# A transformer block on one core: the norms' small sums moved to VectorE, the gate's exponentials kept in PSUM, and the experts' low half made on VectorE from PSUM with the gate in three rounded passes

## The chip, the cores and the metric

The kernel is one program on one core of a Trainium2 chip. Its metric is the device time of one execution in microseconds (us). A core has five engines that run side by side, each in the order of its own list: TensorE (PE in the profile, with its weight loads as PEld), VectorE (DVE), ScalarE (ACT), GpSimd (POOL) and SyncE (SP), which here issues transfers only. They wait for one another through semaphores. TensorE writes to PSUM, which has eight banks of 128x512 numbers; VectorE and ScalarE read and write both PSUM and SBUF.

## What is computed

The inputs are four sequences of 512 tokens with 128 features, and a context of 77 tokens with 96 features for each. Two blocks follow one another:

```
x = x + cross_attention(context, layernorm(x), mask)    # queries, and 512 + 77 keys; 2 heads of 64
l2 = layernorm(x)
gates = softmax(l2 @ Wg + bg)                            # 8 experts
out = x + sum over the 2 largest gates e of gates[e] * (l2 @ W[e] + b[e])
```

The attention normalizes each head's queries and keys by their root mean square and takes its keys from the context and from the sequence itself. The experts are computed densely: all 8 outputs of a token are made, and a weight `w` of zero removes the 6 that were not chosen.

## The kernel before

Each of TensorE, VectorE, ScalarE and GpSimd walks a list written out by hand (TENSOR, VECTOR, SCALAR, GPSIMD at the top of the file). An entry is a job's name, a part, and a number in it; TensorE's entries also name the PSUM banks that the job writes. A job first waits for the semaphores of its inputs, and on TensorE `free` waits until the bank's last user has been read (RELEASED says which semaphore tells that). The front (xT, q, k, v, ssk, qT) goes through five parts, two for the first sequence and one for each other; the rear (score, value, den, proj, l2T, gate, low, high) goes through four, one for each sequence p, with four tiles of 128 tokens in each.

The first layer norm: VectorE takes mean and variance (`stats1`), GpSimd negates the mean, adds the floor to the variance, raises it to -1/2 and multiplies (`rstd1`), ScalarE applies it (`apply1`), and TensorE transposes (`xT`). TensorE starts with 14 `warm` transposes of the identity, which GpSimd makes in `ident`, and then transposes the weights; ScalarE copies them (`weights`, L491) before its first `apply1`. `rq` and `rk` are the root mean squares' reciprocals, `QH`/`QL` and `KH`/`KL` the rounded high part of a number and the rest, so that a product of two such pairs takes three passes in the rounded type (`three`, L896 to L900).

The rear for one sequence: `score` (three passes), `exp` on ScalarE, `value`, the sums over the keys on GpSimd and VectorE (`e01`, `e23`, `esum`), `den`, `proj`, and `x2` on VectorE. Then `stats2`, `rstd2` on GpSimd (L441 to L444), `apply2`, and the transpose `l2T`. ScalarE copies the transpose twice, into `l2T` in full and `l2H` rounded (L637); GpSimd subtracts them to make `l2L` (L453). `gate` multiplies the full `l2T` with the full `Wg0` (L1111); VectorE finds the two largest (`logits`), ScalarE exponentiates (`gexp`), and VectorE makes `w` (`top`, L852 to L857). For each tile TensorE computes experts 0 to 3 in `low` and 4 to 7 in `high`, three passes each with 512 columns. ScalarE scales the low half by `w` (L654) and GpSimd adds it up (`pair`, L466 and L467); VectorE multiplies and adds the high half to `x2` (`high`, L876, two tiles for each entry); GpSimd adds the two halves (`res`, L475), and SyncE stores two tiles at a time.

Of the kernel before, what the change touches and what calls it, by code (L numbers as in the profile page):

```python
# [5 lines left out]
ALU = mybir.AluOpType  # L6
# [26 lines left out]
    q 3 0 2   k 3 0 3   value 0 3 -   value 0 4 -   value 1 0 4   value 1 1 -   score 1 2 71   score 1 3 53
    score 1 4 20   ssk 3 0 6   xT 4 0 1   qT 3 0 7   value 1 2 -   value 1 3 -   value 1 4 -   q 4 0 6   k 4 0 3
    den 0 0 5   score 2 0 02   proj 0 0 14   score 2 1 75   ssk 4 0 3   denT 0 0 0   v 4 0 2   qT 4 0 6
    value 2 0 3   value 2 1 -   proj 1 0 57   score 2 2 20   score 2 3 14   den 1 0 6   score 2 4 02
    value 2 2 -   value 2 3 -   value 2 4 -   denT 1 0 1   score 3 0 40   l2T 0 0 2   den 2 0 6   score 3 1 30
# [21 lines left out]
    exp 1 1   k 3 0   apply1 4 0   v 3 0   oT 0 0   exp 1 2   exp 1 3   exp 1 4   lnT 4 0   QH 3 0   oT 1 0
    qsq 4 0   k 4 0   dens 0 0   exp 2 0   exp 2 1   v 4 0   QH 4 0   exp 2 2   exp 2 3   exp 2 4   dens 1 0  # L60
    apply2 0 0   oT 2 0   exp 3 0   l2T 0 0   exp 3 1   dens 2 0   exp 3 2   exp 3 3   gexp 0 0   exp 3 4
    apply2 1 0   oT 3 0   l2T 1 0   low 0 0   low 0 1   dens 3 0   gexp 1 0   apply2 2 0   low 0 2   low 0 3
    low 1 0   low 1 1   low 1 2   l2T 2 0   apply2 3 0   low 1 3   gexp 2 0   l2T 3 0   low 2 0   low 2 1
# [4 lines left out]
    xbo 0 0   rstd1 3 0   rq 2 0   ctx_rk 0 0   rk 2 0   shifted 0 0   e01 0 0   rstd1 4 0   rq 3 0   e01 1 0
    e23 0 0   rk 3 0   e23 1 0   rq 4 0   xbo 1 0   rk 4 0   e01 2 0   xbo 2 0   rstd2 0 0   e23 2 0   xbo 3 0
    rstd2 1 0   e01 3 0   e23 3 0   l2L 0 0   l2L 1 0   rstd2 2 0   pair 0 0   pair 0 1   rstd2 3 0   res 0 0  # L70
    pair 1 0   l2L 2 0   res 0 1   pair 1 1   res 1 0   l2L 3 0   pair 2 0   res 1 1   pair 2 1   res 2 0
# [1088 lines left out]
```

## Time and profile before

| | |
|---|---|
| time, median of 3 runs | 111.68 us (111.6 to 111.75) |
| profiled execution: its own time | 111.59 us |
| its span, first to last instruction | 109.7 us |
| busy: TensorE, ScalarE, GpSimd, VectorE | 99.9, 83.1, 88.1, 70.3 us |
| granted TensorE clock, mean | 0.977 |

The time is 1.9 us longer than the span. A busy share counts the whole span, so an engine can be the one that everything waits for in one stage and idle in another. In a timeline each line has start, duration, engine, line of the kernel, operation, output <- inputs and a count; the difference between two starts tells what an instruction costs on its engine better than its duration does, since the durations of neighbours overlap.

### The profile page before, as it was taken

What the parts mean: (1) busy time and instruction counts of PE and PEld (TensorE: products, weight loads), DVE (VectorE), ACT (ScalarE), POOL (GpSimd) and SP (SyncE); (2) the same over time, 40 slices, a digit from 0 to 9 for tenths busy, and PEclk for the clock granted to TensorE, in tenths of its full rate; (3) what the DMA queues carried; (4) which work ended last, traced back from release to release, by engine and by line L of the source; (5) the groups of instructions that cost most, each with busy time, mean ns of one, the idle gap of its engine ahead of it and who ended that gap; (6) DMA issues with size and microseconds to landing.
All of it is one profiled execution on the core that took longest, in us unless ns stands there. A gap on an engine that the chain in (4) does not pass through costs nothing.

```text
span 109.7 us, 2319 instructions
## 1 busy us (share of the span) xinstructions
PE 99.9 (91%) x677; PEld 69.0 (63%) x677; DVE 70.3 (64%) x302; ACT 83.1 (76%) x194; POOL 88.1 (80%) x105
## 2 busy tenths in 40 slices
PE   4989999999999999999999999999999979999300
PEld 4969898853752765585743577356887868778100
DVE  0469887402564052559602957997887899999950
ACT  0499898999889995695199899849699971997400
POOL 4478799999999997579967079948939999899992
PEclk9999999999999999999999999999999999999955
DMA  2824965000000000000000000000000101101112
GB/s 92 232 45 137 250 173 72 0 0 3 2 6 0 0 0 0 0 0 9 0 0 0 6 0 0 0 0 3 3 6 0 46 2 48 48 6 51 48 48 96
DMA packets 6679, 3.92 MB, mean 36 GB/s; under 512 B 2314, under 2 KB 6282, under 8 KB 6667
## 3 DMA queue, kind: packets, MB, share of 16 engines
q1 hardware_dynamic: 5835, 3.41, 11.5%
q10 hardware_dynamic: 832, 0.36, 1.2%
q8 instruction: 6, 0.10, 0.4%
q14 instruction: 6, 0.05, 0.2%
HBM read 2.72 MB, written 1.05 MB: 34 GB/s over the span
## 4 chain that ended last, share of the span: by engine, by line
PE 62%; POOL 11%; DVE 11%; issue 6%; ACT 6%; POOLq 1%; ACTq 0%
PE PS L1052 17%; PE PS L1031 15%; DVE part L876 6%; PE PS L948 4%; PE PS L966 3%; PE PS L976 3%; PE PS L907 3%; PE PS L957 3%; DVE acc L876 3%; POOL l2L L453 3%; PE PS L1092 3%; POOL pair L466 2%; POOL x L475 2%; POOL rstd L443 2%; PE PS L985 2%
## 5 line engine op out<-in xcount | busy, mean ns | idle before, releaser
L596 ACT ACTIVATE probs<-PS,shift,rk 128x512 f32<-128x512 f32 x32 | 22.6, 781 | 4.3 <-PE PS L1031 4.1
L654 ACT ACTIVATE scaled<-PS,w 128x128 f32<-128x128 f32 x64 | 17.5, 396 | 3.5 <-PE PS L900 2.7
L1052 PE MATMUL PS<-probs,V_sb 128*64 128x512 f32 x64 | 15.4, 603 | 0.0
L898 PE MATMUL PS<-WeH,l2H 128*128 128x512 f32 x32 | 13.1, 410 | 0.6 <-issue 0.6
L466 POOL TENSOR_TENSOR pair<-scaled 128x512 f32<-128x512 f32 x8 | 10.3, 1283 | 3.0 <-ACT scaled L654 2.2
L899 PE MATMUL PS<-WeL,l2H 128*128 128x512 f32 x32 | 12.6, 395 | 0.0
L900 PE MATMUL PS<-WeH,l2L 128*128 128x512 f32 x32 | 12.6, 395 | 0.0
L423 POOL TENSOR_TENSOR e<-probs,probs 128x1024 f32<-128x1024 f32 x4 | 9.5, 2365 | 0.9 <-ACT probs L596 0.9
L414 POOL TENSOR_TENSOR esum<-probs,probs 128x1024 f32<-128x1024 f32 x4 | 9.5, 2378 | 0.0
L876 DVE SCALAR_TENSOR_TENSOR part<-PS,w,part 128x128 f32<-128x128 f32 x32 | 8.9, 339 | 0.0
L435 POOL TENSOR_TENSOR xbo<-x_sb,bo_b 128x512 f32<-128x512 f32 x4 | 5.5, 1378 | 4.1 <-DVE x L816 4.1
L797 DVE TENSOR_TENSOR esum<-esum,e 128x1024 f32<-128x1024 f32 x4 | 4.9, 1214 | 6.0 <-POOL e L423 6.0
L1052 PEld LDWEIGHTS PS<-probs,V_sb 128*64 128x64 f32 x64 | 4.0, 136 | 7.3 <-issue 6.2
L395 POOL TENSOR_TENSOR rk<-msk,half 128x8 f32<-128x8 f32 (+1 forms) x5 | 6.9, 1390 | 1.2 <-DVE msk L744 1.2
L907 PE MATMUL PS<-ident 128*128 128x128 f32 x30 | 6.1, 353 | 1.5 <-POOL ident L359 1.5
L623 ACT ACTIVATE l<-x,nm,rstd 128x127 f32<-128x127 f32 x16 | 6.7, 506 | 1.0 <-POOL nm L444 1.0
L1031 PE MATMUL PS<-QH,KH 64*128 64x512 f32 x32 | 7.3, 443 | 0.1
L389 POOL TENSOR_TENSOR rq<-msq,half 128x8 f32<-128x8 f32 (+1 forms) x5 | 7.0, 1400 | 0.4
L898 PEld LDWEIGHTS PS<-WeH,l2H 128*128 128x128 f32 x32 | 6.0, 188 | 2.0 <-issue 0.8
L453 POOL TENSOR_TENSOR l2L<-l2T,l2H 128x512 fp32r<-128x512 f32 x4 | 5.6, 1392 | 1.8 <-ACT l2H L637 1.8
L900 PEld LDWEIGHTS PS<-WeH,l2L 128*128 128x128 f32 x32 | 6.0, 188 | 1.5
L899 PEld LDWEIGHTS PS<-WeL,l2H 128*128 128x128 f32 x32 | 6.0, 188 | 1.2
(145 smaller groups left out, 260.2 us busy)
## 6 DMA issues: line engine op xcount, KB each, us to landing
out_dram<-x SPq DMA_DIRECT2D x8, 128.0 KB, 1.7
x_sb<-in_x_dram SPq DMA_DIRECT2D x3, 256.0 KB, 3.9
We_sb<-in_L_ffn_W_dram SPq DMA_DIRECT2D x1, 512.0 KB, 5.5
We_end<-in_L_ffn_W_dram SPq DMA_DIRECT2D x1, 512.0 KB, 9.1
x_sb<-in_x_dram SPq DMA_DIRECT2D x2, 128.0 KB, 2.5
Wlkv_sb<-in_L_xattn_Wlkv_dram ACTq DMA_DIRECT2D x1, 128.0 KB, 3.0
ctx_sb<-in_ctx_dram SPq DMA_DIRECT2D x1, 115.5 KB
Wkv_sb<-in_L_xattn_Wkv_dram ACTq DMA_DIRECT2D x1, 96.0 KB, 2.8
```

The source lines that it names most:

```text
L414: pool.tensor_tensor(esum[p % 2][:, :, s], probs[p % 2][0][:, :, s], probs[p % 2][1][:, :, s], ALU.add).then_inc(e01_made, 1)
L423: pool.tensor_tensor(e23[:, :, s], probs[p % 2][2][:, :, s], probs[p % 2][3][:, :, s], ALU.add).then_inc(e23_made, 1)
L466: step(pool.tensor_tensor(pair[:], scaled[m % 2][:, :, 0:EH // 2], scaled[m % 2][:, :, EH // 2:EH], ALU.add))
L596: act.activation(probs[p % 2][n][:, h, s], ps[:, s], ACT.Exp, bias=shift[:, 0:1], scale=rk[:, b, n, h:h + 1]).then_inc(probs_made, 1)
L654: last = act.activation(scaled[m // 2 % 2][:, m % 2, e], ps[:, e], ACT.Copy, scale=w[:, m, e:e + 1])
L876: last = dve.scalar_tensor_tensor(dst, bank("high", p, 2 * n + k)[:, e * C:(e + 1) * C], w[:, m, EH + e:EH + e + 1], src, ALU.mult, ALU.add)
L898: pe.matmul(dst, lH, rH, start=True, stop=False)
L899: pe.matmul(dst, lH, rL, start=False, stop=False)
L900: return pe.matmul(dst, lL, rH, start=False, stop=True)
L907: pe.transpose(bank("warm", p, n)[:, 0:P], ident[:], ident[:])
L1031: last = pe.matmul(bank("score", p, n, h)[0:P if n < T else M, 0:(e - a) * P], k, queries[r, b % 2, a * P:e * P], start=(step == 0), stop= ...
L1052: last = pe.matmul(bank("value", p, 0)[h * D:(h + 1) * D, s], v, pr, start=(n == 0), stop=(n == KT - 1))
```

## The change

The negated mean and the floored variance are made on VectorE, by small reductions over a padded place that holds the floor (`floors_made`); the root mean square's floor likewise, with the division by 64 moved into ScalarE's square. ScalarE copies only `l2H`; VectorE makes `l2L` straight from the transpose in PSUM, which keeps its bank until then. `Wg0` is split into `WgH` and `WgL` (in `split`), and `gate` uses `three`. The exponentials and the chosen ones lie behind the gate's logits in its PSUM bank (`gate_part`), which stays held until `w` is made. A factor of `rstd1`'s floor went into a scaled `ln_gain` for `lnT`. GpSimd fills its constants (`blanks`, four fills more) ahead of `ident`. All four lists are reordered: among others all four `high 0` come before `den 2`.

```diff
-    warm 0 14 7   weights 0 0 0   warm 1 2 7   weights2 0 0 1   warm 2 4 7   xT 0 0 2   warm 3 6 7   xT 1 0 3
-    warm 4 1 7   k 0 0 4   q 0 0 5   k 1 0 6   q 1 0 7   ctxT 0 0 0   v 0 0 1   v 1 0 2   maskT 0 0 3   ssk 0 0 4
...
-    score 3 2 41   score 3 3 57   gate 0 0 2   denT 2 0 0   score 3 4 36   proj 2 0 14   value 3 0 2
-    value 3 1 -   value 3 2 -   value 3 3 -   value 3 4 -   l2T 1 0 5   low 0 0 7   low 0 1 3   gate 1 0 6
-    den 3 0 0   proj 3 0 14   denT 3 0 2   low 0 2 5   low 0 3 7   low 1 0 3   l2T 2 0 0   low 1 1 6   low 1 2 5
-    high 0 0 1   high 0 1 2   high 0 2 4   high 0 3 7   low 1 3 3   high 1 0 6   high 1 1 5   gate 2 0 1
-    high 1 2 2   high 1 3 0   l2T 3 0 4   low 2 0 7   gate 3 0 3   low 2 1 1   low 2 2 4   low 2 3 5   high 2 0 6
-    high 2 1 7   low 3 0 3   high 2 2 1   high 2 3 4   high 3 0 0   low 3 1 2   low 3 2 5   low 3 3 3
-    high 3 1 6   high 3 2 7   high 3 3 2
...
+    warm 0 14 7   weights 0 0 0   warm 1 2 7   weights2 0 0 1   warm 2 4 7   xT 0 0 2   warm 3 2 7   xT 1 0 3
+    warm 4 4 7   k 0 0 4   q 0 0 5   k 1 0 6   q 1 0 7   ctxT 0 0 0   ssk 0 0 1   ssk 1 0 2   v 0 0 3
...
+    score 3 2 27   score 3 3 34   high 0 0 5   high 0 1 0   high 0 2 1   high 0 3 2   den 2 0 7   score 3 4 34
+    value 2 4 -   value 3 0 0   value 3 1 -   denT 2 0 5   proj 2 0 12   den 3 0 3   value 3 2 -   value 3 3 -
+    value 3 4 -   denT 3 0 4   l2T 1 0 7   proj 3 0 63   low 0 0 1   gate 1 0 2   low 0 1 5   low 0 2 0
+    low 0 3 7   l2T 2 0 1   high 1 0 3   high 1 1 4   low 1 0 6   low 1 1 5   low 1 2 0   low 1 3 7   gate 2 0 2
+    high 1 2 1   l2T 3 0 6   high 1 3 3   high 2 0 4   high 2 1 5   low 2 0 0   low 2 1 7   low 2 2 1   low 2 3 3
+    gate 3 0 2   low 3 0 6   low 3 1 0   high 2 2 7   high 2 3 4   low 3 2 5   low 3 3 1   high 3 0 3
+    high 3 1 2   high 3 2 6   high 3 3 4
 """
...
-    qn 4 0   msk 4 0   x2 0 0   stats2 0 0   QL 4 0   esum 2 0   x2 1 0   stats2 1 0   logits 0 0   x2 2 0
-    top 0 0   stats2 2 0   esum 3 0   logits 1 0   top 1 0   x2 3 0   stats2 3 0   high 0 0   high 0 1
-    logits 2 0   high 1 0   top 2 0   logits 3 0   high 1 1   top 3 0   high 2 0   high 2 1   high 3 0   high 3 1
...
+    qn 3 0   kL 4 0   ssq 4 0   msk 4 0   QL 3 0   qn 4 0   x2 1 0   QL 4 0   l2L 0 0   stats2 1 0   logits 0 0
+    top 0 0   esum 2 0   high 0 0   high 0 1   esum 3 0   x2 2 0   stats2 2 0   l2L 1 0   x2 3 0   logits 1 0
+    stats2 3 0   top 1 0   l2L 2 0   high 1 0   logits 2 0   high 1 1   top 2 0   l2L 3 0   high 2 0   logits 3 0
+    top 3 0   high 2 1   high 3 0   high 3 1
...
-    ident 0 0   blanks 0 0   rstd1 0 0   rstd1 1 0   ctx_rstd 0 0   rstd1 2 0   rq 0 0   rk 0 0   rq 1 0   rk 1 0
...
+    blanks 0 0   ident 0 0   rstd1 0 0   rstd1 1 0   ctx_rstd 0 0   rstd1 2 0   rq 0 0   rq 1 0   rk 0 0   rk 1 0
...
+    e23 2 0   e01 3 0   e23 3 0   rstd2 2 0   pair 0 0   res 0 0   rstd2 3 0   pair 0 1   res 0 1   pair 1 0
+    res 1 0   pair 1 1   res 1 1   pair 2 0   res 2 0   pair 2 1   res 2 1   pair 3 0   pair 3 1   res 3 0
+    res 3 1
...
 
+        def gate_part(p, n):
+
+            tiles = REAR[p][2] - REAR[p][1]
+            return bank("gate", p, 0)[:, n * T * E:n * T * E + tiles * E].rearrange("p (t e) -> p t e", e=E)
...
-            "l2T": lambda p, n: (l2T_made, p + 1),
-            "gate": lambda p, n: (lgs_made, p + 1),
+            "l2T": lambda p, n: (l2L_made, p + 1),
+            "gate": lambda p, n: (w_made, p + 1),
...
             def blanks_(p, n):
+                for sums, floor in ((cmv[:, :, 2:3], LN_EPS), (mv1[:, :, :, 2:3], LN_EPS * LN_EPS / (1.0 + LN_EPS)),
+                                    (ssq[:, :, :, :, 1:2], RMS_EPS * RMS_EPS), (mv2[:, :, :, 2:3], LN_EPS)):
+                    pool.memset(sums, floor).then_inc(floors_made, 1)
...
                 b, a, e = FRONT[p]
                 pool.wait_ge(mv1_made, p + 1)
-                pool.tensor_scalar(nmean1[:, b, a:e], mv1[:, b, a:e, 0], -1.0, None, ALU.mult)
                 pool.wait_ge(half_made, 1)
-                step(pool.tensor_scalar(var1[:, b, a:e], mv1[:, b, a:e, 1], 1.0 + LN_EPS, LN_EPS * LN_EPS, ALU.mult, ALU.add))
                 step(pool.tensor_tensor(rstd1[:, b, a:e], var1[:, b, a:e], half[:, 0:e - a], ALU.pow))
                 pool.tensor_tensor(nm1[:, b, a:e], nmean1[:, b, a:e], rstd1[:, b, a:e], ALU.mult).then_inc(rstd1_made, 1)
...
-                step(pool.tensor_scalar(msq[:, b, a:e], ssq[:, b, a:e], 1.0 / D, RMS_EPS * RMS_EPS, ALU.mult, ALU.max))
...
-            def l2L_(p, n):
...
-                pool.tensor_tensor(l2L[:, b % 2, a * P:e * P], l2T[:, b % 2, a * P:e * P],
-                                   l2H[:, b % 2, a * P:e * P].bitcast(F32), ALU.subtract).then_inc(l2L_made, 1)
...
-            def l2T_(p, n):
+            def l2H_(p, n):
                 b, a, e = REAR[p]
                 act.wait_ge(l2T_done, p + 1)
                 if b >= 2:
-
                     act.wait_ge(gate_done, through(REAR, b - 2, T))
-                    act.wait_ge(l2L_made, through(REAR, b - 2, T))
                     act.wait_ge(low_done, T * (b - 1))
                     act.wait_ge(high_done, T * (b - 1))
-                for dst in (l2T, l2H):
-                    last = act.copy(dst[:, b % 2, a * P:e * P], bank("l2T", p, 0)[:, 0:(e - a) * P])
-                last.then_inc(l2T_made, 1)
+                act.copy(l2H[:, b % 2, a * P:e * P], bank("l2T", p, 0)[:, 0:(e - a) * P]).then_inc(l2H_made, 1)
 
...
             def gexp_(p, n):
                 b, a, e = REAR[p]
                 act.wait_ge(lgs_made, p + 1)
-                act.activation(eg[:, b * T + a:b * T + e], lgs[:, b * T + a:b * T + e], ACT.Exp).then_inc(eg_made, 1)
+                act.activation(gate_part(p, 1), lgs[:, b * T + a:b * T + e], ACT.Exp).then_inc(eg_made, 1)
...
-                    last = dve.bn_aggr(mv1[:, b, t], stat1[:, b, t])
-                last.then_inc(mv1_made, 1)
+                    last = dve.bn_aggr(mv1[:, b, t, 0:2], stat1[:, b, t])
+                dve.wait_ge(dve_step, step(last))
+                dve.wait_ge(floors_made, 2)
+                dve.tensor_reduce(nmean1[:, b, a:e], mv1[:, b, a:e, 0:1], AX.X, ALU.max, negate=True)
+                dve.tensor_reduce(var1[:, b, a:e], mv1[:, b, a:e, 1:3], AX.X, ALU.add).then_inc(mv1_made, 1)
...
-                dve.tensor_reduce(ssq[:, b, a:e], qsq[:, b % 2, a:e].rearrange("p t (h d) -> p t h d", d=D), AX.X,
-                                  ALU.add).then_inc(ssq_made, 1)
+                dve.wait_ge(floors_made, 3)
+                dve.wait_ge(dve_step, step(dve.tensor_reduce(ssq[:, b, a:e, :, 0], qsq[:, b % 2, a:e].rearrange("p t (h d) -> p t h d", d=D),
+                                                             AX.X, ALU.add)))
+                dve.tensor_reduce(msq[:, b, a:e], ssq[:, b, a:e], AX.X, ALU.max).then_inc(ssq_made, 1)
...
+            def l2L_(p, n):
+
+                b, a, e = REAR[p]
+                dve.wait_ge(l2H_made, p + 1)
+                if b >= 2:
+                    dve.wait_ge(gate_done, through(REAR, b - 2, T))
+                    dve.wait_ge(low_done, T * (b - 1))
+                    dve.wait_ge(high_done, T * (b - 1))
+                dve.tensor_tensor(l2L[:, b % 2, a * P:e * P], bank("l2T", p, 0)[:, 0:(e - a) * P],
+                                  l2H[:, b % 2, a * P:e * P].bitcast(F32), ALU.subtract).then_inc(l2L_made, 1)
...
-                summed = step(dve.tensor_reduce(esm[:, s], eg[:, s], AX.X, ALU.add))
+                summed = step(dve.tensor_reduce(esm[:, s], gate_part(p, 1), AX.X, ALU.add))
                 dve.wait_ge(dve_step, summed - 1)
-                step(dve.scalar_tensor_tensor(ew[:, s], marked[:, s, 0:E], CHOSEN, eg[:, s], ALU.is_equal, ALU.mult))
+                step(dve.scalar_tensor_tensor(gate_part(p, 2), marked[:, s, 0:E], CHOSEN, gate_part(p, 1), ALU.is_equal, ALU.mult))
                 dve.wait_ge(dve_step, summed)
                 dve.wait_ge(dve_step, step(dve.reciprocal(erc[:, s], esm[:, s])))
-                dve.tensor_tensor(w[:, s], ew[:, s], erc[:, s].unsqueeze(2).to_broadcast([P, g, E]),
+                dve.tensor_tensor(w[:, s], gate_part(p, 2), erc[:, s].unsqueeze(2).to_broadcast([P, g, E]),
                                   ALU.mult).then_inc(w_made, 1)
 
...
             def gate_(p, n):
                 b, a, e = REAR[p]
                 free("gate", p, 0)
-                pe.wait_ge(l2T_made, p + 1)
-                pe.wait_ge(biases_in, 32)
-                for t in range(a, e):
-                    last = pe.matmul(bank("gate", p, 0)[:, (t - a) * E:(t - a + 1) * E], l2T[:, b % 2, t * P:(t + 1) * P],
-                                     Wg0[:], start=True, stop=True)
+                pe.wait_ge(l2L_made, p + 1)
+                pe.wait_ge(WgL_made, 1)
+                for t in range(a, e):
+                    c = slice(t * P, (t + 1) * P)
+                    last = three(bank("gate", p, 0)[:, (t - a) * E:(t - a + 1) * E], l2H[:, b % 2, c], l2L[:, b % 2, c],
+                                 WgH[:], WgL[:])
                 last.then_inc(gate_done, 1)
...
```

## Rows read from the trace of the kernel before

**Rows 1.** The page: busy us (share of the span) of each engine, and TensorE's granted clock in tenths
```profile
PE 99.9 (91%) x677; PEld 69.0 (63%) x677; DVE 70.3 (64%) x302; ACT 83.1 (76%) x194; POOL 88.1 (80%) x105
...
PEclk9999999999999999999999999999999999999955
```

**Rows 2.** Timeline of the first 9 us: start, duration, engine, line, operation, tiles, count
```profile
1.16 0.29 POOL L359 TENSOR_SCALAR_AFFINE_SELECT ident<-ident 128x128 f32<-128x128 f32 x1 [0.24 <-POOL ident L357]
...
1.40 0.31 POOL L363 MEMSET lg<- 128x256 f32 x1
...
1.51 3.25 PE L907 MATMUL PS<-ident 128*128 128x128 f32 x14 [1.51 <-POOL ident L359]
...
1.69 0.20 POOL L365 MEMSET two<- 128x128 f32 x1
...
5.43 0.48 ACT L491 COPY WT<-PS 128x384 f32<-128x384 f32 x1 [1.47 <-PE PS L916]
...
8.50 0.70 PE L957 MATMUL PS<-lnT,WT 128*128 128x256 f32 x2
```

**Rows 3.** Timeline of TensorE in the rear stage
```profile
74.49 1.00 PE L1111 MATMUL PS<-Wg,l2T 128*128 128x8 f32 x8
75.41 0.64 PE L1066 MATMUL PS<-esum,ones 128*32 128x256 f32 x8
75.87 0.62 PE L1071 MATMUL PS<-probs,ones 77*32 77x256 f32 x8
...
90.05 0.47 PE L898 MATMUL PS<-WeH,l2H 128*128 128x512 f32 x1 [0.56 <-issue]
...
101.76 0.40 PE L899 MATMUL PS<-WeL,l2H 128*128 128x512 f32 x1
101.99 0.39 PE L900 MATMUL PS<-WeH,l2L 128*128 128x512 f32 x1
```

**Rows 4.** Groups by line over the whole span: busy us, mean ns | idle before, releaser
```profile
L842 DVE TENSOR_REDUCE two<-top 128x8 f32<-128x8 f32 x4 | 0.6, 153 | 0.0
...
L453 POOL TENSOR_TENSOR l2L<-l2T,l2H 128x512 fp32r<-128x512 f32 x4 | 5.6, 1392 | 1.8 <-ACT l2H L637 1.8
```

**Rows 5.** Timeline of VectorE, from the front to the end
```profile
45.68 0.69 DVE L753 TENSOR_TENSOR KL<-PS,KH 128x512 fp32r<-128x512 f32 x1 [0.65 <-ACT KH L551]
...
75.52 0.19 DVE L837 COPY lg<-PS 128x32 f32<-128x32 f32 x1 [0.49 <-PE PS L1111]
...
77.09 0.19 DVE L852 TENSOR_REDUCE esm<-eg 128x4 f32<-128x32 f32 x1
77.19 0.18 DVE L854 SCALAR_TENSOR_TENSOR ew<-marked,eg 128x32 f32<-128x32 f32 x1
...
77.52 0.19 DVE L857 TENSOR_TENSOR w<-ew,erc 128x32 f32<-128x32 f32 x1
...
78.05 0.25 DVE L808 RECIPROCAL rden<-PS 128x4 f32<-128x4 f32 x2 [0.34 <-PE PS L1080]
...
80.74 0.87 DVE L824 BATCH_NORM_STATS2 stat<-x 128x6 f32<-128x128 f32 x4
81.65 0.38 DVE L827 BATCH_NORM_AGGREGATE mv<-stat 128x2 f32<-128x6 f32 x4
...
91.26 0.87 DVE L854 SCALAR_TENSOR_TENSOR ew<-marked,eg 128x32 f32<-128x32 f32 x1
...
92.25 0.70 DVE L857 TENSOR_TENSOR w<-ew,erc 128x32 f32<-128x32 f32 x1
...
97.36 0.59 DVE L876 SCALAR_TENSOR_TENSOR part<-PS,w,x 128x128 f32<-128x128 f32 x2
...
99.43 0.60 DVE L876 SCALAR_TENSOR_TENSOR part<-PS,w,x 128x128 f32<-128x128 f32 x2
...
105.11 0.59 DVE L876 SCALAR_TENSOR_TENSOR acc<-PS,w,part 128x128 f32<-128x128 f32 x2
```

**Rows 6.** Timeline of GpSimd at the end
```profile
106.20 1.40 POOL L475 TENSOR_TENSOR x<-low,acc 128x256 f32<-128x256 f32 x2
```

More of the change, by code:

```diff
@@ L33 @@
[L33 to L37, printed above, removed]
@@ new lines @@
+    value 0 1 -   xT 3 0 2   score 0 3 15   score 0 4 36   score 1 0 04   value 0 2 -   value 0 3 -
+    score 1 1 15   score 1 2 36   score 1 3 04   value 0 4 -   value 1 0 1   value 1 1 -   value 1 2 -
+    den 0 0 5   proj 0 0 36   score 1 4 04   denT 0 0 7   k 3 0 5   v 3 0 2   q 3 0 0   xT 4 0 4   ssk 3 0 3
+    value 1 3 -   value 1 4 -   k 4 0 6   q 4 0 7   v 4 0 2   qT 3 0 4   ssk 4 0 5   den 1 0 3   proj 1 0 10
+    score 2 0 62   score 2 1 54   denT 1 0 3   qT 4 0 7   l2T 0 0 2   value 2 0 6   value 2 1 -   score 2 2 45
@@ L59 @@
[L59 to L63, printed above, removed]
@@ L64 @@
-    gexp 3 0   low 2 2   low 2 3   low 3 0   low 3 1   low 3 2   low 3 3
+    weights 0 0   apply1 0 0   apply1 1 0   weights2 0 0   lnT 0 0   lnT 1 0   k 0 0   qsq 0 0   k 1 0   qsq 1 0
+    ctxT 0 0   apply1 2 0   v 0 0   ctx_k 0 0   lnT 2 0   v 1 0   QH 0 0   QH 1 0   qsq 2 0   ctx_v 0 0   v 2 0
+    k 2 0   exp 0 0   exp 0 1   apply1 3 0   QH 2 0   exp 0 2   exp 0 3   exp 0 4   exp 1 0   exp 1 1   exp 1 2
+    exp 1 3   oT 0 0   apply1 4 0   dens 0 0   lnT 3 0   exp 1 4   k 3 0   v 3 0   qsq 3 0   lnT 4 0   oT 1 0
@@ new lines @@
+    k 4 0   qsq 4 0   v 4 0   QH 3 0   apply2 0 0   dens 1 0   exp 2 0   exp 2 1   QH 4 0   l2H 0 0   exp 2 2
+    exp 2 3   exp 2 4   gexp 0 0   exp 3 0   exp 3 1   exp 3 2   exp 3 3   apply2 1 0   exp 3 4   dens 2 0
+    oT 2 0   dens 3 0   oT 3 0   l2H 1 0   apply2 2 0   low 0 0   low 0 1   low 0 2   gexp 1 0   l2H 2 0
+    low 0 3   low 1 0   apply2 3 0   low 1 1   low 1 2   gexp 2 0   low 1 3   l2H 3 0   low 2 0   low 2 1
+    low 2 2   low 2 3   gexp 3 0   low 3 0   low 3 1   low 3 2   low 3 3
@@ L65 @@
 """
 GPSIMD = """
-    ident 0 0   blanks 0 0   rstd1 0 0   rstd1 1 0   ctx_rstd 0 0   rstd1 2 0   rq 0 0   rk 0 0   rq 1 0   rk 1 0
[L68 to L71, printed above, removed]
@@ L212, in build @@
         l2 = sb("l2", [P, 2, T, C])
-        l2T = sb("l2T", [P, 2, S])
         l2H = sb("l2H", [P, 2, S], F32R)
@@ L477, in _ @@
             walk(GPSIMD, dict(ident=ident_, blanks=blanks_, shifted=shifted_, rstd1=rstd1_, rq=rq_, rk=rk_, ctx_rstd=ctx_rstd_, ctx_rk=ctx_rk_,
-                              e01=e01_, e23=e23_, xbo=xbo_, rstd2=rstd2_, l2L=l2L_, pair=pair_, res=res_))
+                              e01=e01_, e23=e23_, xbo=xbo_, rstd2=rstd2_, pair=pair_, res=res_))
         @block.scalar
@@ L657, in _ @@
             walk(SCALAR, dict(apply2=apply2_, apply1=apply1_, weights=weights_, weights2=weights2_, lnT=lnT_, qsq=qsq_, QH=QH_, k=k_, v=v_, ctxT=ctxT_, ctx_k=ctx_k_,
-                              ctx_v=ctx_v_, exp=exp_, dens=dens_, oT=oT_, l2T=l2T_, gexp=gexp_, low=low_))
+                              ctx_v=ctx_v_, exp=exp_, dens=dens_, oT=oT_, l2H=l2H_, gexp=gexp_, low=low_))
         @block.vector
@@ L776, in ctx_stats_ @@
                 for b in range(B):
-                    last = dve.bn_aggr(cmv[:, b], cstat[:, b])
-                last.then_inc(cmv_made, 1)
+                    last = dve.bn_aggr(cmv[:, b, 0:2], cstat[:, b])
+                dve.wait_ge(dve_step, step(last))
+                dve.wait_ge(floors_made, 1)
+                dve.tensor_reduce(cvar[:], cmv[:, :, 1:3], AX.X, ALU.add).then_inc(cmv_made, 1)
             def ctx_apply_(p, n):
@@ L835, in logits_ @@
                 dve.wait_ge(pads_made, 1)
-                logits = bank("gate", p, 0)[:, 0:g * E].rearrange("p (t e) -> p t e", e=E)
+                logits = gate_part(p, 0)
                 dve.wait_ge(dve_step, step(dve.tensor_copy(lg[:, s, 0:E], logits)))
@@ L881, in high_ @@
                             last.then_inc(acc_made, 1)
-            walk(VECTOR, dict(consts=consts_, gain=gain_, shift=shift_, mask=mask_, cbias=cbias_, split=split_, stats1=stats1_,
+            walk(VECTOR, dict(consts=consts_, ln_gain=ln_gain_, gain=gain_, shift=shift_, mask=mask_, cbias=cbias_, split=split_, stats1=stats1_,
                               ssq=ssq_, qn=qn_, kL=kL_, QL=QL_, ctx_kL=ctx_kL_, msk=msk_, ctx_stats=ctx_stats_, ctx_apply=ctx_apply_,
                               ctx_ms=ctx_ms_, esum=esum_, x2=x2_, stats2=stats2_,
-                              logits=logits_, top=top_, high=high_))
+                              l2L=l2L_, logits=logits_, top=top_, high=high_))
         @block.tensor
```

78 lines of the change are left out of this document (40 added, 38 removed).

## The prediction

> **What bounds the kernel now.** I read the page first: TensorE is busy 91% of the span at full granted clock, the other engines 64 to 80% [rows 1]. A busy matmul can hide a wait, so I then read TensorE's timeline by the distance between starts. From the first `k` at 8.50 to the last pass at 101.99 [rows 2, 3] there is always work: a pass of 512 columns in the rounded type starts 0.23 us after the one before (101.76 to 101.99), and in the experts the passes follow at that distance without a break. Comparing each kind's distances with its closest ones, I find some 2.2 us in this stretch that are waits or fillers for one; the largest is the stall of 0.56 before 90.05, where the transpose `l2T 3` and `low 2 0` stand behind each other [rows 3]. So what counts is TensorE's list, with three things around it: how soon it starts, what its own work costs, and the tail behind it.
>
> The start: the 14 warm transposes wait for `ident` (1.51) and take until the weights' transposes, whose copy by ScalarE begins at 5.43; from there ScalarE has no gap up to `lnT 0`, after which `k 0` starts at 8.50 [rows 2].
>
> The tail: the last pass ends at 102.4, VectorE's last `high` at 105.70, 3.3 later, because VectorE is behind; GpSimd then has two `res` left, ending at 107.60 [rows 3, 5, 6]; the last store and the end take 2.1 more (109.7 less 107.6).
>
> **The change part by part.**
>
> *GpSimd's order at the start.* `ident` now waits for the three old fills, which took from 1.40 to 1.89, 0.5 [rows 2], and four new small ones. Their price is between nothing and that of the large fill, 0.31; they are tiny, I take 0.08 each, 0.3 in all. Since every step from `ident` to `k 0` is back to back, TensorE's work moves by +0.8 (0.5 to 1.7). ScalarE's new order (`apply1 1` before `weights2`) holds the same five jobs ahead of `lnT 0`, and costs nothing.
>
> *The gate.* Four matmuls in full precision are 8 passes and took 0.92 (74.49 to 75.41), 0.115 each, though each has only 8 columns [rows 3]. In three rounded passes a gate has 12. The trace has no rounded pass that narrow. Bounds: 0.058 for a narrow pass with 32 weight columns (8 from 75.41 to 75.87), and 0.23 for a rounded one with 512 columns [rows 3]. The weights here are 128 columns as in the old gate, so I take its 0.115: 1.38 for a gate, +0.46, and +1.8 for four (-0.9 to +7.5).
>
> A rule of the Trainium skill speaks against counting this at all. "Trainium Kernel Development and Optimization", Performance Expectations, calls matmul busy time a bad measure and weight-load busy share a good one. That share is 63% [rows 1]; taken as TensorE's true load it leaves room for 16 more short passes, the term would be 0 and the sum 1.8 lower. I keep the term because starts, not busy time, show the queue full.
>
> *Waits taken away.* The reordering removes the three warm transposes ahead of `q 2` and puts `low 3 0`, `low 3 1` and others between `l2T` and its users. I take all 2.2 as removed (0 to 2.2).
>
> *Waits added.* Reading the new list against the others I see places where TensorE can come too early: `xT 3` behind ScalarE's `apply1 3`, `score 1 3` behind `exp 1 0`, which has its bank, and `k 3` behind `lnT 3`, which ScalarE makes after `dens 0`. A wait of this sort cost 0.56 [rows 3]; I take 0.9 for them together (0 to 3).
>
> TensorE's end: 102.4 + 0.8 + 1.8 - 2.2 + 0.9 = 103.7.
>
> *VectorE.* `l2L` moves here from GpSimd's 1.39 [rows 4]; the same operation on the same shape, `KL`, took 0.69 [rows 5]. Each `stats2` gets two reductions of 0.15 to 0.19 [rows 4, 5], +0.35. `ew` took 0.87 and `w` 0.70 where GpSimd ran beside them and 0.18 and 0.19 where it did not [rows 5]; with one input in PSUM I take the short ones, 0.6 for a `top` (1.7 if not). Is VectorE then the bound? From `x2 3` on its list holds `x2 3` 2.7 (78.05 to 80.74), `stats2` 1.65, three `logits` at 1.57 (75.52 to 77.09), three `top` 1.8, two `l2L` 1.4 and six `high` at 2.07 (97.36 to 99.43) [rows 5]: 2.7 + 1.65 + 4.7 + 1.8 + 1.4 + 12.4 = 24.6. Before there were eight `high` and 27.65 (78.05 to 105.70): `high 0` is now done while TensorE still computes scores. `x2 3` can start when `proj 3` ends; behind that TensorE has 28 expert products at 0.70, three gates, two transposes of some 0.45 and some 0.5 at changes of kind, 25.1, so it ends at 103.7 - 25.1 = 78.6. VectorE could be through at 103.2, and will be waiting for TensorE instead.
>
> *GpSimd* loses four `l2L` and two small operations in every `rstd` and one in every `rq`. Its rounds of `pair`, `low` and `res` are then no longer behind. This is worth nothing on TensorE's path, but takes one `res` off the tail.
>
> *The tail.* The last `high` pair needs 2.07; the pair before it can't end sooner than 1.85 after `high 3 1`, whose passes end two tiles, 1.4, before TensorE does: 0.45 + 2.07 = 2.5 after TensorE's end. One `res` of 0.7 [rows 6] with its start, 0.75; the store, 2.1. Sum 5.35, in place of 3.3 + 1.9 + 2.1 = 7.3.
>
> End: 103.7 + 5.35 = 109.05, against 109.72: -0.7. ScalarE loses four copies of 0.6, which shortens nothing by itself, as it is not late at the end. The profiled execution took 111.59, 0.1 from the median; so 110.9.
>
> **The rivals.**
>
> *New waits take the gain.* With 1.5 us of them in place of 0.9, and the rest as above, 111.5 to 111.7. For it: nothing in the old trace shows how the new list meshes. Against: ScalarE has less to do.
>
> *TensorE has room after all.* The extra passes fit under others, +0 for the gates: 109.1. Against it are the starts in [rows 3]; for it, that short passes with a weight load each may overlap otherwise in the rounded type. This is also the time that the Trainium skill's rule above would give.
>
> *It meshes better.* No new waits: 110.0.
>
> *Slower: a narrow rounded pass is dear.* All four gates sit in TensorE's full queue. Above 0.13 us for a pass (48 x 0.015 = 0.7 more) the gain is gone; at 0.15 the time is 112.6, at the 0.23 of a wide pass 116.5. For it: a rounded pass that narrow is nowhere in the trace. Against: the old gate's passes are set by their weight loads, not their columns.
>
> *Slower: `l2L` is late.* `gate` and every expert product now wait for VectorE, where `l2L 2` stands behind `stats2 3` and `top 1`, and `top 1` waits for ScalarE's `gexp 1`, behind three `low`. By my walk through the lists `l2L 2` is ready about 1.2 us before `gate 2`. From 1.2 + 0.7 = 1.9 us late it decides; 2.7 late gives 110.9 + 1.5 = 112.4.
>
> **How the numbers follow.** A measurement of this kernel tells about 0.2% from no change. Chances: my forecast 0.42 (own range 110.4 to 111.4), better mesh 0.12, room on TensorE 0.12, gain eaten 0.12, dear passes 0.10, late `l2L` 0.12. Faster: nearly all of the forecast's and the two faster ones', 0.63; same 0.14; slower 0.23. From 109.4, which cuts off half of the case at 109.1 and the luckiest mesh, to 112.5, which takes in the late `l2L` and leaves out the dear passes, about 0.8 remains.
>
> **What would show it.** Right: the first `k` near 9.3; a gate near 1.4 from its start to the next job's; no stall over 0.6 on TensorE from 78 on; `high` waiting for TensorE at the end with the last one 2.5 behind it; one `res` after it; `ew` and `w` at 0.2. Wrong: VectorE still 3 us behind TensorE, or gates over 1.6, or a stall of TensorE ahead of a gate or a first `low`; and on the other side a `k` that starts at 8.5, which would say that the fills were hidden.

## The result, and the profile after

The changed kernel takes 111.33 us (median of 17 runs, 110.95 to 111.46) where the kernel before takes 111.69: a ratio of 0.9967, 95% interval 0.9958 to 0.9976. It is faster by 0.33%, on the predicted side and inside the range, but by 0.36 us where 0.8 (110.9) was forecast. The profiled execution took 111.44, its span 109.6. Four single executions in a slower state (113.61 of the kernel before, 119.14 of `tail_and_ident`, 117.58 and 118.8 of `l2L_on_gpsimd`) are no part of the comparisons.

The page of the changed kernel, busy us of each engine and the granted clock:

```profile
PE 100.9 (92%) x689; PEld 70.8 (65%) x689; DVE 72.6 (66%) x333; ACT 80.9 (74%) x190; POOL 76.8 (70%) x81
...
PEclk9999999999999999999999999999999999999995
```

Against [rows 1], GpSimd has 11.3 us less work, VectorE 2.3 more, TensorE 1.0 more. These totals don't give the answer: the engine that lost 11 us ends 0.2 earlier (107.43 against 107.60, [rows 6]).

The start, in the timeline:

```profile
1.79 0.29 POOL L365 TENSOR_SCALAR_AFFINE_SELECT ident<-ident 128x128 f32<-128x128 f32 x1 [0.24 <-POOL ident L363]
...
2.14 3.25 PE L928 MATMUL PS<-ident 128*128 128x128 f32 x14 [2.14 <-POOL ident L365]
...
6.06 0.48 ACT L487 COPY WT<-PS 128x384 f32<-128x384 f32 x1 [2.08 <-PE PS L937]
...
9.03 0.70 PE L978 MATMUL PS<-lnT,WT 128*128 128x256 f32 x2
```

Each of these stands 0.53 to 0.63 behind its row in [rows 2].

TensorE at `gate 3`, and at its end:

```profile
94.70 0.17 PE L919 MATMUL PS<-WgH,l2H 128*128 128x8 f32 x1
94.73 0.25 PE L920 MATMUL PS<-WgL,l2H 128*128 128x8 f32 x1
94.84 0.25 PE L921 MATMUL PS<-WgH,l2L 128*128 128x8 f32 x1
...
95.96 0.48 PE L919 MATMUL PS<-WeH,l2H 128*128 128x512 f32 x1
...
102.80 0.39 PE L921 MATMUL PS<-WeH,l2L 128*128 128x512 f32 x1
```

The narrow rounded passes start 0.11 after each other; the gate takes 1.26 (94.70 to 95.96). TensorE ends at 103.2. From the first `k` to there it is 94.16 us, against 93.88 before [rows 2, 3].

The other engines at the end, ScalarE, VectorE and GpSimd:

```profile
98.34 4.41 ACT L647 ACTIVATE scaled<-PS,w 128x128 f32<-128x128 f32 x16 [0.79 <-DVE w L878]
```

```profile
98.07 0.19 DVE L878 TENSOR_TENSOR w<-PS,erc 128x32 f32<-128x32 f32 x1
...
101.21 0.35 DVE L897 SCALAR_TENSOR_TENSOR part<-PS,w,x 128x128 f32<-128x128 f32 x1 [0.27 <-PE PS L921]
...
105.20 0.60 DVE L897 SCALAR_TENSOR_TENSOR acc<-PS,w,part 128x128 f32<-128x128 f32 x2
```

```profile
99.71 0.74 POOL L463 TENSOR_TENSOR low<-pair 128x256 f32<-128x256 f32 x1
101.08 0.74 POOL L471 TENSOR_TENSOR x<-low,acc 128x256 f32<-128x256 f32 x1 [0.62 <-DVE acc L897]
101.78 1.29 POOL L462 TENSOR_TENSOR pair<-scaled 128x512 f32<-128x512 f32 x1
103.15 0.73 POOL L463 TENSOR_TENSOR low<-pair 128x256 f32<-128x256 f32 x1
104.01 1.26 POOL L462 TENSOR_TENSOR pair<-scaled 128x512 f32<-128x512 f32 x1
105.35 0.73 POOL L463 TENSOR_TENSOR low<-pair 128x256 f32<-128x256 f32 x1
106.03 1.40 POOL L471 TENSOR_TENSOR x<-low,acc 128x256 f32<-128x256 f32 x2
```

VectorE now waits for TensorE in `high` and ends at 105.80, 2.6 behind it, as forecast. But GpSimd does not stand behind VectorE with one `res` left; it has two, and before them a row of jobs that follow one another since 101.08. There it waited 0.62 for VectorE's `acc` with `res 2 1`, while what `pair 3 0` needs (the scaled blocks of the first two tiles, the first half of ScalarE's 4.41) was there at about 100.6 (in `tail_order` below, `pair 3 0` starts 2.27 after that group's start). So the span ends 6.4 after TensorE, where the forecast had 5.35.

### The profile page after: what moved, and what is told of

It is laid out like the page before. It is cut to its first block and busy times, and to the rows that moved or that the text cites. A ratio compares the mean times of both kernels' runs of the same rounds, so it can differ in the third digit from the quotient of the medians.

```text
span 109.6 us, 2374 instructions
## 1 busy us (share of the span) xinstructions
PE 100.9 (92%) x689; PEld 70.8 (65%) x689; DVE 72.6 (66%) x333; ACT 80.9 (74%) x190; POOL 76.8 (70%) x81
## 3 DMA queue, kind: packets, MB, share of 16 engines
q1 hardware_dynamic: 5835, 3.41, 11.3%
HBM read 2.72 MB, written 1.05 MB: 34 GB/s over the span
## 5 line engine op out<-in xcount | busy, mean ns | idle before, releaser
L449 POOL TENSOR_TENSOR rstd<-var,half 128x4 f32<-128x4 f32 x4 | 4.1, 1013 | 7.7 <-DVE var L838 7.7
L897 DVE SCALAR_TENSOR_TENSOR part<-PS,w,x 128x128 f32<-128x128 f32 x16 | 5.2, 346 | 3.5 <-PE PS L921 3.4
```

What stands on the lines that cost most here:

```text
L897: last = dve.scalar_tensor_tensor(dst, bank("high", p, 2 * n + k)[:, e * C:(e + 1) * C], w[:, m, EH + e:EH + e + 1], src, ALU.mult, ALU.add)
```

## The experiments

My first theory (A throughout, unless a text says otherwise) was: TensorE's side went as forecast, and the missing gain is in the tail, where GpSimd's own chain ends last. Rivals: the gates' extra passes cost nothing, the start costs nothing that arrives, the PSUM exponentials and the moved `l2L` do not matter, or the end is set by something else. Times are medians; the ratio, with its 95% interval, is to the kernel before, measured on the same chip. The changed kernel has 0.9967.

**`pair 3 0` ahead of `res 2 1` in GpSimd's list.**

```diff
-    ... pair 2 1   res 2 1   pair 3 0   pair 3 1   res 3 0
+    ... pair 2 1   pair 3 0   res 2 1   pair 3 1   res 3 0
```

> The changed kernel with one swap in GpSimd's list: pair 3 0 ahead of res 2 1. In the changed kernel's trace pair 3 0 starts at 101.78 only because res 2 1 before it waits until 101.08 for VectorE, and two res stand at the end, 106.03 to 107.43. Theory A, the tail is GpSimd's order: pair 3 0 starts near 100.5, the last low is through before 105.4, only one res follows VectorE's last acc at 105.8, and the end comes 0.6 to 0.7 sooner: a time 0.6 to 0.7 below the changed kernel's 111.33, 110.65. Theory B, the tail is ScalarE's late low half (its last scaled ends at 102.75) or the stores: the two res stay at the end and the time stays within 0.15 of 111.33.

Measured: 110.63 us, ratio 0.9906 (0.989 to 0.9922), span 108.8. GpSimd's timeline:

```profile
100.25 1.29 POOL L462 TENSOR_TENSOR pair<-scaled 128x512 f32<-128x512 f32 x1
101.61 0.74 POOL L463 TENSOR_TENSOR low<-pair 128x256 f32<-128x256 f32 x1
102.31 0.73 POOL L471 TENSOR_TENSOR x<-low,acc 128x256 f32<-128x256 f32 x1
103.21 1.27 POOL L462 TENSOR_TENSOR pair<-scaled 128x512 f32<-128x512 f32 x1 [0.17 <-POOL x L471]
104.56 0.73 POOL L463 TENSOR_TENSOR low<-pair 128x256 f32<-128x256 f32 x1
105.24 1.40 POOL L471 TENSOR_TENSOR x<-low,acc 128x256 f32<-128x256 f32 x2
```

The wait of 0.62 is gone and the end moves from 107.43 to 106.64. In this execution TensorE was also 0.34 earlier from the start on (its first `k` came at 8.69), so some 0.45 of the 0.79 is the order's. The median is lower by 0.70, but it is flattered by the same luck: five of the six spans here are 108.7 or 108.8 and one 109.1, while of the changed kernel's 17 spans five are 109.1 to 109.3 and twelve 109.5 or 109.6. The expectation of one `res` at the end was a miss: there are still two.

**`ident` ahead of the fills again.**

```diff
-    blanks 0 0   ident 0 0   rstd1 0 0 ...
+    ident 0 0   blanks 0 0   rstd1 0 0 ...
```

> The changed kernel with ident ahead of blanks in GpSimd's list, as before the change. Theory A, the start is back to back from ident to the first k: ident is ready 0.63 sooner (1.51 against 2.14), the first k starts near 8.5 instead of 9.03, and all that follows moves with it: 0.5 less, 110.8. Theory B, the transfers or ScalarE's order hold the first k, or the later stages absorb it: no change, 111.3.

Measured: 110.79 us, 0.9922 (0.9909 to 0.9935), span 109.0. The first `k` starts at 8.50, and TensorE's work is earlier by 0.53 to 0.59 all the way to its last pass (102.22 for 102.80). GpSimd ends at 106.86 for 107.43. This delay at the start arrives whole at the end.

**Both together.**

> Both: ident ahead of blanks, and pair 3 0 ahead of res 2 1. Theory A, the two lie on one path, one at its start and one at its end, so they add: 1.1 to 1.2 less than the changed kernel, 110.2. Theory B, they overlap (the tail is behind something that does not move with the start): no more than the larger of the two alone.

Measured: 110.41 us (median of three), 0.989 (0.9872 to 0.9908), span 108.6: 0.92 less than the changed kernel's median. In the traces GpSimd's end moves by 0.99 (107.43 to 106.44), and the two edits alone moved it by 0.45 (with the early start taken out) and 0.57: they add, as theory A has it; what was too large in its 1.1 to 1.2 is the order's share. GpSimd then works from `pair 3 0` (100.04) to 106.44 with one gap of 0.17, behind a sum of its own. `pair 3 0` stands only 0.14 behind the `low` before it (99.16 to 99.90), so `scaled`, and with it `w 3`, holds GpSimd by no more than that.

**`gate 3` ahead of `low 2 3`, on top of both.** This asks whether an earlier `w 3` starts that chain earlier.

> The version with ident first and pair 3 0 ahead of res 2 1, and gate 3 one expert product earlier in TensorE's list (ahead of low 2 3). In tail_and_ident GpSimd works without a gap from pair 3 0 (100.04) to its end (106.44), and pair 3 0 waits for ScalarE's scaled, which waits for w 3 (97.78). Theory A, the end is set by w 3 through ScalarE and GpSimd: gate 3 comes 0.7 sooner, but VectorE is in high 2 0 until then, so w 3 comes 0.3 sooner and the end too: 110.2 against 110.5. Theory B, the end is set by TensorE and VectorE: no change, 110.5.

Measured: 110.41 us, 0.988 (0.9865 to 0.9895), span 108.5: no change against the run before. ScalarE's last `scaled` group starts 0.08 earlier and `pair 3 0` at 100.01 for 100.04. The expected gain of 0.3 did not come. `gate 3` itself starts 0.74 earlier (93.40 for 94.14), but `gexp 3` only 0.03 (96.65 for 96.68): it stands behind `low 2 3` in ScalarE's list, and ScalarE was the later one (VectorE's logits were there at 96.02).

**A gate of two passes for three.** It leaves out the product of `l2L` with `WgH`.

```diff
-    last = three(bank("gate", p, 0)[...], l2H[...], l2L[...], WgH[:], WgL[:])
+    pe.matmul(dst, l2H[:, b % 2, c], WgH[:], start=True, stop=False)
+    last = pe.matmul(dst, l2H[:, b % 2, c], WgL[:], start=False, stop=True)
```

> The changed kernel with the gate in two rounded passes, l2H x WgH and l2H x WgL; it leaves out l2L x WgH, so the logits lack a small part. It has as many passes (8 for a gate) as the gate in full precision had. Theory A, TensorE's list is full and a narrow pass costs 0.11: 16 passes less are 1.8 us less at TensorE's end, and nearly all of it arrives: 1.3 to 1.8 less, 109.5 to 110.0. Theory B, TensorE has room and short passes are free: within 0.2 of 111.33. A rival in between: VectorE and GpSimd take over as the bound at the end, and 0.5 to 1.0 arrives.

Measured: 110.0 us, 0.9869 (0.9839 to 0.9899), span 108.1. After the four gates TensorE's stream is earlier by 0.46, 0.91, 1.35 and 1.80: 16 passes at 0.1125 each. Its last pass:

```profile
100.99 0.39 PE L921 MATMUL PS<-WeH,l2L 128*128 128x512 f32 x1
```

So the passes lie in a full queue, and the rival that TensorE has room is refuted. The Trainium skill ("Trainium Kernel Development and Optimization", Performance Expectations) calls the busy share of the weight loads a good metric; read as TensorE's load, as the rival did, the 65% here would leave a third of its time to spare, and this run speaks against that reading. 1.3 of the 1.8 arrives in the time. The rest is GpSimd's: its row of jobs starts 0.91 earlier than in the changed kernel (81.82 for 82.73), the wait of 0.62 ahead of `res 2 1` is gone, and it ends 1.44 earlier (105.99), without a wait since 81.82.

**The same with the new GpSimd order.**

> gate_two_passes (l2L x WgH left out of the gate) with pair 3 0 ahead of res 2 1. With two passes TensorE ended 2.2 sooner than in the changed kernel (100.99 against 102.80 for the last pass's start, 1.8) and the time fell by 1.3. Theory A, the missing 0.5 is GpSimd's chain at the end, and with w 3 at 96.95 its end is set by its own work: the swap gives 0 to 0.3 more here, 109.7 to 110.0. Theory B, TensorE's end is what counts and the swap gives the same 0.7 as it did in tail_order: 109.3.

Measured: 110.39 us, 0.9879 (0.9853 to 0.9906), span 108.2. No gain over the run without the order (the intervals overlap). `pair 3 0` starts at 99.72, and the rest follows at the distances seen above, to 106.10. With TensorE 1.8 us earlier GpSimd is in one row of jobs, and `res 2 1` had no wait left for the swap to remove. (All six spans are 108.2, while the times go from 110.01 to 110.86, so the median says less here than the span.)

**The exponentials and `ew` in SBUF again.**

```diff
-    act.activation(gate_part(p, 1), lgs[...], ACT.Exp)
+    act.activation(eg[:, b * T + a:b * T + e], lgs[...], ACT.Exp)
-    dve.scalar_tensor_tensor(gate_part(p, 2), marked[:, s, 0:E], CHOSEN, gate_part(p, 1), ...)
+    dve.scalar_tensor_tensor(ew[:, s], marked[:, s, 0:E], CHOSEN, eg[:, s], ...)
```

> The changed kernel with the gate's exponentials and the chosen ones back in SBUF tiles of their own (eg, ew), nothing else. Theory A, as in the prediction: ew and w are stretched again where GpSimd runs beside them, up to 0.7 each, but VectorE has room before each high, and TensorE's list does not move: the time stays within 0.15 of 111.33. Theory B, at the end w 3 is on the path of the tail, because ScalarE's last four low and GpSimd's last pair wait for it: w 3 comes 0.5 to 1.2 later and 0.3 to 1.0 of it arrives, 111.6 to 112.3.

Measured: 113.02 us, 1.0111 (1.0096 to 1.0127), span 111.2: 1.7 slower than the changed kernel. VectorE, ScalarE and GpSimd in the timeline (the window ends before ScalarE's last two blocks):

```profile
98.55 0.73 DVE L877 SCALAR_TENSOR_TENSOR ew<-marked,eg 128x32 f32<-128x32 f32 x1
...
99.40 1.12 DVE L880 TENSOR_TENSOR w<-ew,erc 128x32 f32<-128x32 f32 x1
```

```profile
100.61 3.72 ACT L649 ACTIVATE scaled<-PS,w 128x128 f32<-128x128 f32 x14 [2.19 <-DVE w L880]
```

```profile
98.50 0.73 POOL L473 TENSOR_TENSOR x<-low,acc 128x256 f32<-128x256 f32 x1
99.19 1.28 POOL L464 TENSOR_TENSOR pair<-scaled 128x512 f32<-128x512 f32 x1
...
102.74 0.74 POOL L473 TENSOR_TENSOR x<-low,acc 128x256 f32<-128x256 f32 x1 [1.45 <-DVE acc L899]
...
107.67 1.40 POOL L473 TENSOR_TENSOR x<-low,acc 128x256 f32<-128x256 f32 x2
```

The two operations take 0.73 and 1.12 for 0.20 and 0.19, that is 1.5 more for `top 3`. With `gexp 3` 0.8 later too (98.07 for 97.24), the last `scaled` group starts at 100.61 for 98.34, 2.3 later, and GpSimd ends 1.6 later. TensorE's last pass is only 0.42 later. GpSimd's 1.6 are two waits: 0.76 for `scaled` ahead of the `pair` at 96.31, and 1.45 in place of 0.62 for VectorE's `acc` ahead of `res 2 1`, since `high 2 1` stands behind `top 3` in VectorE's list. The part that I gave no price, since VectorE has slack, is worth more than the 16 extra passes of the gates, because ScalarE and VectorE both need `w` before they can feed GpSimd.

**`l2L` on GpSimd again, from a full copy that ScalarE makes,** behind `e01 2`, `rstd2 2`, `res 0 0` and `pair 1 1`.

> The changed kernel with l2L back on GpSimd (behind e01 2, rstd2 2, res 0 0 and pair 1 1) from a full copy l2T that ScalarE makes again. Theory A, the move is worth nothing by itself on TensorE's path: within 0.15 of 111.33. Theory B, gate 1 and gate 3 follow l2L at once in the new list, so that l2L, 0.6 longer and queued on GpSimd behind a pair, holds TensorE by 0.6 at gate 1 and 1.2 at gate 3, and GpSimd's tail gets 1.3 more work: 1.2 to 2.5 slower than the changed kernel, 112.5 to 113.8.

Measured: 115.95 us (median of four, 115.67 to 117.3), 1.04 (1.0346 to 1.0455); the profiled execution took 116.2, its span 114.4, 4.8 longer than the changed kernel's: more than either theory. (`l2L`, which the title calls the experts' low half, is what the rounding of `l2H` leaves over; it has nothing to do with the low experts.) GpSimd makes `l2L 3` at its place in the list, and TensorE waits ahead of `gate 3`:

```profile
98.13 1.26 POOL L460 TENSOR_TENSOR l2L<-l2T,l2H 128x512 fp32r<-128x512 f32 x1
```

```profile
97.70 0.40 PE L924 MATMUL PS<-WeH,l2L 128*128 128x512 f32 x1
99.50 0.24 PE L922 MATMUL PS<-WgH,l2H 128*128 128x8 f32 x1 [1.40 <-issue]
```

`gate 3` comes 1.6 later by it. The rest of the 4.8 by which it is late are stalls ahead of `gate 0` (1.0) and `gate 1` (0.6), and a stretch behind `gate 1` in which TensorE's clock fell. Busy time and granted clock by stretch:

```profile
78.00:82.00 4.00, 3.48 (x33) 2.71 (x31) 2.47 (x10) 3.77 (x11) 2.27 (x3) 1.00 0.03 6
82.00:86.00 4.00, 4.00 (x14) 3.13 (x14) 2.87 (x25) 2.15 (x8) 1.06 (x1) 0.57 0.00 0
86.00:94.00 8.00, 8.00 (x47) 6.83 (x46) 4.67 (x29) 7.07 (x25) 7.61 (x10) 1.00 0.05 16
```

(The columns: length, then PE, PE's weight loads, VectorE, ScalarE, GpSimd, the granted clock, the share of the DMA engines and GB/s.) From 82.20 to 85.61 eight passes of 512 columns start 0.43 apart in place of 0.23: 1.5 lost to the clock in this execution. This run judges one placing in a list that was made for VectorE's `l2L`; the cost of the move as such it bounds only from above.

**The rear norms' small operations on GpSimd again, without VectorE's two reductions.**

```diff
+    pool.tensor_scalar(nmean2[...], mv2[:, b, a:e, 0], -1.0, None, ALU.mult)
+    step(pool.tensor_scalar(var2[...], mv2[:, b, a:e, 1], 1.0, LN_EPS, ALU.mult, ALU.add))
-    dve.tensor_reduce(nmean2[...], mv2[:, b, a:e, 0:1], AX.X, ALU.max, negate=True)
-    dve.tensor_reduce(var2[...], mv2[:, b, a:e, 1:3], AX.X, ALU.add)
```

> The changed kernel with one part undone: the rear norms' two small operations (minus the mean, variance plus floor) are made by GpSimd again, in rstd2, and VectorE's two reductions in stats2 are gone. Theory A: GpSimd's two small operations lie in a chain from stats2 to l2H, but TensorE always has other work there, and GpSimd has gaps; VectorE gets 0.35 us for each of four tiles back and waits for TensorE at the end anyway: less than 0.25 either way. Theory B: the small operations moved are what let l2T and gate come in time; with some 0.4 to 0.7 us more on GpSimd for each rstd2 TensorE stalls ahead of an l2T or a gate: 0.3 to 1.5 slower.

Measured: 111.4 us, 0.9963 (0.9949 to 0.9978), span 109.6: the changed kernel's time. GpSimd's last two `res` start at 106.07 for 106.03. GpSimd's two small operations take 0.57 more in its row (85.60 to 86.17), and the wait of 0.62 ahead of `res 2 1` is gone in exchange. So this part is worth nothing in this list, as the wait takes it in; with the wait removed first it was not tried.

**The last `res` on VectorE,** in the changed kernel:

```diff
 VECTOR
-    top 3 0   high 2 1   high 3 0   high 3 1
+    top 3 0   high 2 1   high 3 0   high 3 1   res 3 1
 GPSIMD
-    res 3 1
```

> The changed kernel with one thing moved: the last res (the sum of low and acc for the last two tiles) is made by VectorE after its last high, in place of GpSimd; the last store waits for it. Theory A (GpSimd's own chain ends the kernel): GpSimd's end comes 0.7 us earlier (its two closing res are 1.40 together, 106.03 to 107.43), VectorE's sum starts once the last low is there (106.1) and takes 0.2 to 0.5, so the last store is released at 106.6 to 106.75 in place of 107.43: the time falls by 0.6 to 0.85, to 110.5 to 110.75. Theory B (the end is TensorE's last pass and what VectorE does behind it, as the forecast's tail had it, with GpSimd not behind): the sum on VectorE stands behind high 3 1 (105.8) in either case and the time changes by less than 0.2.

Measured: 111.15 us, 0.9936 (0.992 to 0.9952), span 109.4; VectorE's end:

```profile
106.10 0.93 DVE L912 TENSOR_TENSOR x<-low,acc 128x256 f32<-128x256 f32 x1 [0.30 <-POOL low L465]
```

It waits for GpSimd's `low`, 0.30, as A said, and ends at 107.03 for 107.43. The gain is 0.2 by the medians, 0.35 by the ratios, and not 0.6 to 0.85, as the sum took 0.93 for 0.2 to 0.5: it ends 0.28 after GpSimd's own `res` beside it (106.03 to 106.75).

**The same on top of the best version so far.**

> The best version so far (pair 3 0 ahead of res 2 1, ident ahead of the fills, gate 3 ahead of low 2 3; 110.41 us) with the last res on VectorE too. Theory A: GpSimd is without a gap from pair 3 0 (100.0) to 106.43; without its last res of 0.7, and with VectorE's sum (0.2 to 0.5) behind low at 105.05 and high 3 1 at 105.2, the store is released at 105.6 to 105.75: 0.65 to 0.8 less, 109.6 to 109.8. Theory B: some later job sets the end, less than 0.2 of change.

Measured: 110.18 us, 0.9857 (0.9839 to 0.9875), span 108.3. The sum (105.29, 0.72 long) ends at 106.01 for 106.43. The gain of 0.2 over 110.41 is not clear of the noise (the intervals overlap) and below the expected 0.65 to 0.8, again by the length of the sum, which ends 0.28 after GpSimd's `res` (105.00 to 105.73). This is the fastest version that computes the reference: 1.4% faster than the kernel before.

**Less work on GpSimd at the end.** In the last two rounds `pair` is left out, and `low` adds two of the four scaled blocks.

```diff
+    if m >= 6:
+        pool.tensor_tensor(low[m % 2][:], scaled[m % 2][:, :, 0], scaled[m % 2][:, :, 1], ALU.add).then_inc(low_made, 1)
+        return
```

> The changed kernel with work left out on GpSimd alone: in the last two rounds pair is not made, and low is the sum of two of the four scaled blocks, so half of the low experts' sum is missing for four tiles. GpSimd has 2.6 us less to do at the end, and can no longer be behind. Theory A (the forecast's tail was worked out rightly for a GpSimd that is not behind; the 1.05 us that it is short of are GpSimd's own chain): GpSimd waits for VectorE's last acc (105.80), one res of 0.7 stands behind it, to 106.5 to 106.6; the span is 108.55 to 108.75 and the time 110.3 to 110.6. Theory B (VectorE or the stores behind the end were mis-sized too): the span stays above 109.

Measured: 110.55 us, 0.9881 (0.9859 to 0.9903), span 108.5. TensorE's last pass, VectorE's last line and GpSimd's last two:

```profile
102.49 0.39 PE L924 MATMUL PS<-WeH,l2L 128*128 128x512 f32 x1
```

```profile
104.89 0.60 DVE L900 SCALAR_TENSOR_TENSOR acc<-PS,w,part 128x128 f32<-128x128 f32 x2
```

```profile
103.57 0.73 POOL L474 TENSOR_TENSOR x<-low,acc 128x256 f32<-128x256 f32 x1 [0.29 <-DVE acc L900]
105.64 0.72 POOL L474 TENSOR_TENSOR x<-low,acc 128x256 f32<-128x256 f32 x1 [1.34 <-DVE acc L900]
```

Now GpSimd does wait for VectorE, 1.34, with one `res` behind it, and the tail is what the forecast drew: 102.88 to 108.5 is 5.6, made of 2.6, 0.9 and 2.1. This is the run that shows the cause: 0.8 of the 1.05 missing in the tail is GpSimd's own work, and the rest is spread over the three terms (forecast 2.5, 0.75 and 2.1). Of the 1.1 by which the span is shorter than the changed kernel's, 0.3 is again an early start (the first `k` at 8.73).

## Why the prediction was right in sign and too large in size

**The step that failed** is the tail: "Its rounds of `pair`, `low` and `res` are then no longer behind", and from it "One `res` of 0.7 with its start, 0.75" and the sum of 5.35. Measured: two `res`, and 6.4 from TensorE's end to the span's. I took what GpSimd lost in work as what it gains at the end. Where its row of jobs begins shows why that fails. The first `pair` before and after:

```profile
77.94 1.30 POOL L466 TENSOR_TENSOR pair<-scaled 128x512 f32<-128x512 f32 x1
```

```profile
82.73 1.28 POOL L462 TENSOR_TENSOR pair<-scaled 128x512 f32<-128x512 f32 x1 [4.68 <-ACT scaled L647]
```

The new lists put all four `high 0` ahead of `low 0`, so the eight rounds of `pair`, `low` and `res` begin 4.8 later, after a wait of 4.68. From there to 107.43 GpSimd has 24.7 us, of which 24.1 are those rounds and one `rstd2`, and 0.62 the wait ahead of `res 2 1`. A round takes it 2.88 (89.70 to 92.58), while TensorE needs 2.8 for the same two tiles (12 passes at 0.233), so GpSimd can't catch up. And two of the four `l2L` that it lost lay ahead of all this (at 71.40 and 74.43 before).

The last decision point, `w 3` (98.26), gives nearly the same end: ScalarE's blocks for two tiles (98.34 to about 100.6), then on GpSimd two rounds of `pair` and `low` and three `res`, 6.4 us from `pair 3 0` (100.04) to the end (106.44) where both edits were made. GpSimd was free for it 0.14 before. These two chains of nearly the same length explain the runs: an earlier `w 3` alone gave nothing (`tail_ident_gate3`), a row that began 0.91 earlier and lost its wait ended 1.44 earlier (`gate_two_passes`), and a later `w` cost 1.6 (`exps_in_sbuf`). No run moved `low 0` forward, so what that would give is not shown. No engine's total shows any of this. From [rows 5, 6] I could have read that VectorE was through at 105.70 and the two closing `res` stand back to back from 106.20, which says that GpSimd was the late one, and counted its jobs back from there.

**The start.** +0.8 forecast, +0.53 measured; the four new small fills cost 0.03 to 0.06 each, from 0.73 to 0.92 for all four, and `ident` came 0.63 later. `ident_first` gave the whole of it back.

**The gate.** +0.46 for each, from the old gate's 0.115 a pass; 0.1125 measured by leaving passes out, 0.45 for the four that a gate has more. The rival of dear narrow passes fell in the same run, and so did "TensorE has room after all".

**Waits.** Removed 2.2, added 0.9, a net of -1.3. TensorE's stretch from the first `k` grew by 0.28; less 1.8 for the gates that is -1.5. No stall of over 0.6 is to be seen from 78 on. The two terms were not tested one by one; the net is right to 0.2, which may be luck. So neither "new waits take the gain" nor a late `l2L` came about. TensorE ended at 103.2, 0.5 before the forecast 103.7; this good luck hid half of the tail's miss: -0.5 + 1.05 is the 0.55 by which the span (109.6 for 109.05) is longer.

**VectorE.** 2.6 behind TensorE against 2.5, and waiting for it: right. Short `ew` and `w` entered the forecast only as part of VectorE's load, and that was wrong: they are worth 1.7 in this list (`exps_in_sbuf`). It did not harm the forecast, since I took the short ones. "This is worth nothing on TensorE's path", said of the work that GpSimd lost, the moved `l2L` included, does not hold in the new lists either: with `l2L` back on GpSimd, at the places tried, TensorE's last pass is 4.9 later.

**What stays open.** What an earlier `low 0` would give, and how much of the 1.3 us of net waits is removed and how much added, was not tried. What `l2L` on GpSimd would cost in a list made for it was not tried.

## What to carry over

Work out the end of a kernel engine by engine: from its last decision point (here `w 3`), list what each engine must still do, in its order, and take the longest chain; then follow the late engine's row back to its last long wait, and ask whether the change moves that wait. GpSimd lost 11 us of work and ended 0.2 earlier, since its eight last rounds began 4.8 later. Two jobs back to back at the end of an engine, with the other engines' inputs already made, are the sign of it. And a small operation that feeds such a row can be worth more than many passes on the engine that is 92% busy.
